# Another order of the TensorE work inside one attention step

### Which function is being tuned?

```python
mask = local | glob            # |i - j| < 32, or i < 16, or j < 16
scores = jnp.einsum('bhqd,bhkd->bhqk', q, k) * SCALING + mask
attn = jax.nn.softmax(scores, axis=-1)
out = jnp.einsum('bhqk,bhkd->bhqd', attn, v)
x = x + out.reshape(b, s, 2048) @ Wo
x = x + ffn(layernorm(x))
```

### What does the change do?

In each step, the products with v of the unit behind, with the waits that guard them, are issued ahead of the transposes. Before, the order was transposes, scores, products, block; now it is products, transposes, scores, block. The first step of a phase has no products, and the last products of a phase still stand behind its last step.

```diff
                 for s in range(ST):
+                    if s == 1:
+                        pe.wait_ge(s_vlo, vs(p, a, 0) - 1)
+                        pe.wait_ge(s_vx[a], p * 64 + 64)
+                    if s == ST // 2:
+                        pe.wait_ge(s_vlo, vs(p, a, 0))
+                        pe.wait_ge(s_vx2[a], p * 32 + 32)
+                    if s >= 1:
+                        attend(p, a, s - 1)
                     transposed(p, a, s, scales, follows and a == 1 and not scales)
                     if s + 2 < ST or follows:
                         pe.wait_ge(s_tt, unit(p, a, s) + 1)
...
                         scores(*((a, s + 2) if s + 2 < ST else (1 - a, s + 2 - ST)))
-                    if s == 1:
-                        pe.wait_ge(s_vlo, vs(p, a, 0) - 1)
-                        pe.wait_ge(s_vx[a], p * 64 + 64)
-                    if s == ST // 2:
-                        pe.wait_ge(s_vlo, vs(p, a, 0))
-                        pe.wait_ge(s_vx2[a], p * 32 + 32)
-                    if s >= 1:
-                        attend(p, a, s - 1)
                     for name, first, end in beside[s]:
                         beside_block(p, a, names, name, first, end)
```

### What does the profiler show before the change?

The page is one execution under the profiler, slowest core; times in us unless marked ns, Lnnn a source line. Parts: engine busy times, 40 slices in busy tenths (PEclk is TensorE's granted clock), DMA queues, the critical chain, the costliest instruction groups (busy, mean ns, idle before and its releaser), DMA issues.

```text
span 415.2 us, 13234 instructions
## 1 busy us (share of the span) xinstructions
PE 365.4 (88%) x4541; PEld 279.9 (67%) x4541; DVE 306.3 (74%) x977; ACT 236.9 (57%) x619; POOL 183.4 (44%) x310
## 2 busy tenths in 40 slices
PE   0288989998998999899999999999998999797796
PEld 0245758776776867686677768677766988683365
DVE  5977778777877878687787778878886675905972
ACT  1335676677677666866766675677677520108630
POOL 3504545636373654537363645546387300202630
PEclk9999999999999999999999999999999999999999
DMA  7802030312223040303213130210100140000002
GB/s 236 233 0 68 21 89 9 98 28 76 50 68 90 0 104 17 87 17 87 60 45 80 41 87 3 65 27 6 30 14 19 40 165 2 2 0 0 2 25 77
DMA packets 39306, 22.52 MB, mean 54 GB/s; under 512 B 8176, under 2 KB 39024, under 8 KB 39280
## 3 DMA queue, kind: packets, MB, share of 16 engines
q1 hardware_dynamic: 39280, 22.17, 19.7%
HBM read 16.39 MB, written 1.05 MB: 42 GB/s over the span
## 4 chain that ended last, share of the span: by engine, by line
issue 36%; POOL 27%; PE 17%; DVE 12%; ACT 4%; POOLq 2%; DMA 1%; SPq 1%; DVEq 0%; ACTq 0%
POOL pr L389 8%; POOL wsp L384 6%; POOL wsc L379 6%; POOL wsp L381 6%; PE pj L1210 4%; PE ss L1210 4%; PE oo L1357 2%; DVE ot L1031 2%; PE pj L1076 2%; DMA ot<-in_L_attn_Wv_dram 1%; PE oo L1141 1%; DVE v L982 1%; PE pj L1083 1%; DVE xT L696 1%; DVE xn L891 1%
## 5 line engine op out<-in xcount | busy, mean ns | idle before, releaser
L389 POOL TENSOR_TENSOR pr<-pr,ri 128x208 f32<-128x208 f32 x128 | 68.3, 534 | 152.5 <-DVE ri L740 152.4
L512 ACT ACTIVATE pr<-ssc,mn 128x208 f32<-128x208 f32 x128 | 59.9, 468 | 79.7 <-DVE mn L731 79.7
L1076 PE MATMUL pj<-xT,wsp 128*128 128x512 f16 x384 | 94.6, 383 | 8.1 <-DVE xT L696 4.5
L807 DVE TENSOR_TENSOR pt<-tp,pt 128x256 f16<-128x256 f32 x128 | 53.2, 415 | 36.9 <-ACT pt L526 34.3
L1076 PEld LDWEIGHTS pj<-xT,wsp 128*128 128x128 f16 x384 | 33.9, 98 | 41.5 <-DVE q L721 4.9
L1100 PEld LDWEIGHTS ss<-k,q 128*128 128x128 f16 x1152 | 60.8, 98 | 1.4
L1100 PE MATMUL ss<-k,q 128*128 128x128 f16 (+2 forms) x1152 | 60.9, 194 | 0.0
L526 ACT ACTIVATE pt<-tp 128x256 f16<-128x256 f32 x128 | 47.6, 372 | 13.0 <-PE tp L1118 12.9
L731 DVE CUSTOM_DVE_ANT_0 ssc<-ss,mask,sc 128x208 f32<-128x208 f32 x128 | 54.2, 424 | 0.1
L1083 PE MATMUL pj<-wsp,xT 128*128 128x128 f16 x768 | 48.2, 219 | 0.8 <-DVE v L721 0.8
L1117 PE MATMUL tp<-identf,pr 128*128 128x128 f32 x128 | 38.1, 298 | 8.9 <-POOL pr L389 8.9
(11 more groups left out here) (162 smaller groups left out, 658.6 us busy)
## 6 DMA issues: line engine op xcount, KB each, us to landing
wo_st<-in_L_attn_Wo_dram SPq DMA_DIRECT2D x1, 2048.0 KB, 8.9
vext<-v SPq DMA_DIRECT2D x32, 64.0 KB, 2.0
wst<-in_L_attn_Wk_dram SPq DMA_DIRECT2D x14, 128.0 KB, 2.3
wst<-in_L_attn_Wq_dram SPq DMA_DIRECT2D x14, 128.0 KB, 2.3
wst<-in_L_attn_Wv_dram SPq DMA_DIRECT2D x14, 128.0 KB, 2.4
vext<-v SPq DMA_DIRECT2D x32, 48.0 KB, 1.9
wmx<-in_L_attn_Wk_dram SPq DMA_DIRECT2D x12, 128.0 KB, 2.3
wmx<-in_L_attn_Wq_dram SPq DMA_DIRECT2D x12, 128.0 KB, 2.3
```

The lines of the kernel that those rows point to most:

```text
L389: nc.gpsimd.tensor_tensor(pr[:, b, 0:KEYS], pr[:, b, 0:KEYS], ri[:, b:b + 1].to_broadcast([P, KEYS]), ALU.mult).then_inc(s_nm, 1)
L512: nc.scalar.activation(pr[:, b, 0:KEYS], ssc[:, b, :], ACT.Exp, bias=mn[:, b:b + 1], scale=-1.0, accum_out=rs[:, b:b + 1]).then_inc(s_ex, 1)
L807: V.tensor_tensor(pt[:, s % 2, 1, :], tp[s % 2][:, 0:2 * P], pt[:, s % 2, 0, :], ALU.subtract).then_inc(s_lo, 1)
L1076: last = mm(pj[:, bank, :], wsp[:, a, lw, m, c, :], xT[:, c, lx, i * 512:(i + 1) * 512], start=n == 0, stop=n == len(passes) - 1)
```

### What were the times without the change?

| | |
|---|---|
| time, median of 3 runs (range) | 417.12 us (415.84 to 418.62) |
| profiled execution: its own time / its span | 417.16 us / 415.2 us |
| TensorE matmul busy | 365.4 us, 88% of the span |
| VectorE busy | 306.3 us, 74% |
| ScalarE busy | 236.9 us, 57% |
| GpSimd busy | 183.4 us, 44% |
| granted TensorE clock, mean | 0.996 |

### What was expected?

TensorE was taken to set the attention's pace by its amount of work, which stays the same; 1 to 2 us gained against 1 to 2 us of new waits sums to about zero, giving 416.8 us, range 413.5 to 420.0.

### What happened to the run time?

New time over old: 1.0052, so slower.

With the change the kernel took 419.43 us (median of 20 runs, 416.18 to 422.63) against 416.94 us (20 runs, 415.52 to 419.23): ratio 1.0052, 95% interval 1.0032 to 1.0073, so 1.3 to 3.0 us slower. Run once more beside the experiments, the same kernel gave 1.0058 (1.0022 to 1.0093). The forecast was 416.8 us with no clear change of either sign.

A forecast was written before the change was run, and what follows sets the result against it.

The forecast's parts named there:

- no work is added: Attention stage on TensorE: the change removes no instruction and only moves six products of a step, about 0.34 us.
- the products would wait for the low part early in the second head's phase: Two steps early in the second head's phase: products wait about 0.45 and 0.6 us, 1.05 us a pair.
- in steps with a block of 1.5 us the low part is ready in time: Attention steps with a 1.5 us block: the low part the products need is ready, so no new wait there.
- most of the new wait hides in TensorE's wait for the bank of the block at line 1154: Second head's phase: TensorE waits until 172.05 us for the bank anyway, hiding most of 1.05 us; unhidden, eight pairs cost 8.4 us.
- I estimate 1 to 2 us, against 1 to 2 us of new waits. Sum: about zero: Whole attention: 1 to 2 us gained from filled transpose waits, 1 to 2 us lost to new waits, net about zero.
- products could fill the wait of a transpose: Attention steps: products that stood behind a waiting transpose fill some of the 8.7 us of waits for normalised rows, gaining 1 to 2 us.

### Why was the prediction wrong?

The kernel became 2.2 us slower (ratio 1.0052, interval 1.0032 to 1.0073) where no clear change was forecast. The main part that is shown by isolation is 0.98 us in the last of the eight head pairs: the products with v, now first in a step, wait there for the low part of the probabilities, and no other wait covers it. TensorE's waits in that stretch rose from 2.8 to 3.7 us, and its length from 27.51 to 28.49 us. With the old order put back in this pair alone the stretch was 27.49 us. With the new order in this pair alone it was 28.48 us, and the kernel's median lay 1.2 us above before.

Point by point:

- That no work is added was right by the count of matmuls. In the last pair TensorE was busy for 24.72 us before and 24.79 us after. Over four middle pairs it was busy for 142.82 us instead of 141.96 us with the same matmuls, and as the ends of matmuls are modelled, short waits can lie in that.
- That the products would wait for the low part early in the second head's phase was right in place and size: 0.45 and 0.6 us were estimated, 0.39 and 0.50 us measured.
- That in steps with a block of 1.5 us the low part is ready in time was wrong. Within the length of one pair the products also waited 0.28, 0.42 and 0.18 us in three other steps, each behind a block of 1.3 to 1.5 us. So a middle pair had five such waits, 1.8 us together, where two, 1.05 us together, were expected.
- That most of the new wait hides in TensorE's wait for the bank of the block at line 1154 (a part of the global queries' attention) came true for the middle pairs, where a pair took 37.58 us instead of 37.54 us. It was wrong for the last pair: there the block beside the attention belongs to the output projection, the block at line 1154 had no wait in the kernel before, and it started 0.66 us later against the block ahead of it. The rows of one middle pair were carried to all eight pairs.
- The step that failed in the sum is "I estimate 1 to 2 us, against 1 to 2 us of new waits. Sum: about zero". Between 60 and 330 us all of the 8.7 us of waits for normalised rows went and 13.8 us for low parts came, an exchange many times larger than either estimate. All wait rows of TensorE there, with 2.3 us of the projections at line 1076 that the prediction left out, come to 14.8 us in both kernels, but not pair by pair: in four middle pairs they fell by 0.9 us and no time was gained, as the busy time rose by as much; in the last pair they rose by 0.9 us and 0.98 us was lost.
- That products could fill the wait of a transpose was too simple. In this kernel the part that stands first in the step takes the wait for the chain on the other engines. With the products taken one unit further behind, none waited for a low part, but waits for normalised rows (8.1 us) and for banks (11.9 us) took their place, and the attention was longer still, 301.08 us against 300.38 us.
- The range of 413.5 to 420.0 us held the median of the first 20 runs, 419.43 us, near its upper end; the point, 416.8 us, was 2.6 us too low.

The remainder of the 2.2 us isn't settled in full. The two profiled runs met the same single drop of TensorE's granted clock and differ by 2.2 us: 1.45 us inside the attention (298.93 and 300.38 us) and 0.71 us in when it began. That start need not be the change's: it was 36.27 us in this trace of the changed kernel, 35.55 us in another, and 35.56 us before. Of the 1.45 us the last pair holds 0.98 us and the five middle pairs 0.2 us; the rest is within the scatter of the first and the seventh pair. The granted clock also fell to 0.50 more often behind the attention: all three drops in 14 of 32 runs with the change and in none of 58 before, an estimated 0.9 us of the mean. With the kernel before made 1.5 us late behind its attention all three came in 4 of 12 runs, so they can come without the new order, but its median did not rise. Sorting the runs by drops doesn't settle the cost of the order either: without any drop the medians are 0.7 us apart (416.77 us of 7 runs and 416.07 us of 17), with the first drop alone 2.4 us (419.35 us of 11 and 416.97 us of 17).

### What carries over to other kernels?

When parts of a step on an in-order engine are put in another order, a wait that goes from one part can turn up at the part that now stands first, as here; count what covers the new wait in each kind of step, the last pass of a loop above all, where the work beside it is another. A small effect of a reordering is better judged by the length of a stretch that repeats (here the last pair, to 0.02 us) than by the run time, which scattered by several us.

### What did the runs show of the hardware?

Pauses of about 2 us of TensorE in the layer norm and feed-forward part cost more than the pause in some executions: the granted clock was 0.50 behind them, which stretched 5.40 us of matmuls to 7.07 us, 3.87 to 5.31 us and 1.92 to 3.43 us. In other executions of the same kernel the same pauses had no such effect, and the sets of drops that occurred were not the same for kernels that differ by about 1 us ahead of them: with the new order in the last pair alone 8 of 12 runs had, by their mean clocks, the first drop alone and 4 the other two; with all pairs in the new order 14 of 32 had all three and 7 none.
